# Adding the base rows by a diagonal product on TensorE instead of a GpSimd sum in the next block

### What does this kernel compute?

```python
S = S + eye(n)
R = S / clip(S.sum(axis=1, keepdims=True), 1e-12)
Z = zeros_like(X)
Xf, Xa = X, X
for s in range(2):
    A = _adj_from_feats(Xa, W1, W2, W3)   # softmax of the logits, cut to the top 0.9 of the mass
    Xf = R @ Xf
    Xa = A @ Xa
    Z = Z + (Xf @ U1s[s] + Xa @ U2s[s])
Y = X + Z
# then layernorm of Y (gamma, beta), the residual sum, a layernorm, and x @ weight of the next part
```

### What was edited?

The second 16 hops now end with the same diagonal product as the first 16: TensorE adds the diagonal matrix of rowsum times a tile of base, and ScalarE's scaling by 1/rowsum leaves the base rows themselves. ScalarE makes 16 more diagonal matrices, and 16 tiles of base are loaded during the step. In combine and support the load of base and the GpSimd sum are gone; VectorE adds hops and attended rows straight from the loaded tiles.

```diff
-def second_nucleus_step(nc, k, kH, kL, q_rows, Xa_next, addend_rows, hop_sums_out, hop_parts):
+def second_nucleus_step(nc, k, kH, kL, q_rows, Xa_next, addend_rows, base, hop_sums_out, hop_parts):
...
-                sp.dma_start(addend[m % 2][:], tile_rows(addend_rows, m)).then_inc(addend_in[m % 2], 16)
+                rows = tile_rows(addend_rows if m < NT else base, m % NT)
+                sp.dma_start(addend[m % 2][:], rows).then_inc(addend_in[m % 2], 16)
 
             def store_hop(m):
-                if m + 2 < NT:
+                if m + 2 < 2 * NT:
                     load_addend(m + 2)
...
                 for j in range(NT):
                     for n in range(PARTS):
-                        last = nc.tensor.matmul(out, k.AT[:, j, node * P:(node + 1) * P], k.X3[:, j, n, :], start=False,
-                                                stop=m >= NT and j == NT - 1 and n == PARTS - 1)
-                if m < NT:
-                    pe.wait_ge(addend_in[m % 2], 16 * (m // 2 + 1))
-                    pe.wait_ge(diagonal_ready, m + 1)
-                    last = nc.tensor.matmul(out, diagonal[:], addend[m % 2][:], start=False, stop=True)
-                last.then_inc(out_summed, 1)
+                        nc.tensor.matmul(out, k.AT[:, j, node * P:(node + 1) * P], k.X3[:, j, n, :], start=False,
+                                                stop=False)
+                pe.wait_ge(addend_in[m % 2], 16 * (m // 2 + 1))
+                pe.wait_ge(diagonal_ready, m + 1)
+                nc.tensor.matmul(out, diagonal[:], addend[m % 2][:], start=False, stop=True).then_inc(out_summed, 1)
...
-                if m + 1 < NT:
+                if m + 1 < 2 * NT:
                     make_diagonal(m + 1)
...
                 nc.scalar.activation(diagonal[:], k.ident[:], ACT.Copy,
-                                     scale=k.rowsum[:, m:m + 1]).then_inc(diagonal_ready, 1)
+                                     scale=k.rowsum[:, m % NT:m % NT + 1]).then_inc(diagonal_ready, 1)
...
-                for rows, buf in ((base, b_rows), (hops, h_rows), (raised, x_rows), (attended, a_rows)):
+                for rows, buf in ((hops, h_rows), (raised, x_rows), (attended, a_rows)):
                     sp.dma_start(buf[u][:], tile_rows(rows, t)).then_inc(tile_in[u], 16)
...
-        @block.gpsimd
-        def _(pool):
-            for t in range(NT):
-                u = t % RING
-                pool.wait_ge(tile_in[u], 64 * (t // RING + 1))
-                if t >= RING:
-                    pool.wait_ge(x3_ready, t - RING + 1)
-                nc.gpsimd.tensor_tensor(y[u][:], b_rows[u][:], h_rows[u][:], ALU.add).then_inc(added, 1)
-
...
-                dve.wait_ge(added, t + 1)
-                nc.vector.tensor_tensor(y[t % RING][:], y[t % RING][:], a_rows[t % RING][:], ALU.add).then_inc(whole, 1)
+                u = t % RING
+                dve.wait_ge(tile_in[u], 48 * (t // RING + 1))
+                if t >= RING:
+                    dve.wait_ge(x3_ready, t - RING + 1)
+                nc.vector.tensor_tensor(y[u][:], h_rows[u][:], a_rows[u][:], ALU.add).then_inc(whole, 1)
                 dve.wait_ge(whole, t + 1)
                 spread(t, 0)
```

More of the change, by code:

```diff
@@ L2054, in _, with combine_and_support @@
                 select(p)
-def combine_and_support(nc, k, raised, base, hops, attended, gamma, weight, x3):
+def combine_and_support(nc, k, raised, hops, attended, gamma, weight, x3):
     RING = 5
@@ L2064, in combine_and_support @@
     x_rows = [room.take(f"cs_x{u}", [P, D], F32) for u in range(RING)]
-    b_rows = [room.take(f"cs_b{u}", [P, D], F32) for u in range(RING)]
     h_rows = [room.take(f"cs_h{u}", [P, D], F32) for u in range(RING)]
@@ L2077, in combine_and_support @@
     tile_in = [nc.alloc_semaphore(f"cs_tile_in{u}") for u in range(RING)]
-    added = nc.alloc_semaphore("cs_added")
     whole = nc.alloc_semaphore("cs_whole")
@@ L2250, in build @@
                               L2_gnn_U2_1, base, None, None),
-        lambda: second_nucleus_step(nc, k, kH, kL, q_rows, Xa[1], x2U, hop_sums, hop_parts),
-        lambda: combine_and_support(nc, k, raised, base, hop_sums, Xa[1], L2_gnn_gamma, L3_gnn_weight, x3),
+        lambda: second_nucleus_step(nc, k, kH, kL, q_rows, Xa[1], x2U, base, hop_sums, hop_parts),
+        lambda: combine_and_support(nc, k, raised, hop_sums, Xa[1], L2_gnn_gamma, L3_gnn_weight, x3),
         lambda: sum_and_normalise(nc, k, "l3", x3, L3_gnn_bias, out, False),
```

### What did one profiled run look like?

One profiled execution on the slowest core, in us unless ns is written; L12 is line 12 of the kernel. 1 busy time (PEld: TensorE's weight loads), 2 busy tenths in 40 slices (PEclk: granted clock), 3 DMA queues, 4 the chain that ended last, 5 costly groups with the idle time before them and its releaser, 6 DMA issues. The chain is left out here.

```text
span 2681.6 us, 31711 instructions
## 1 busy us (share of the span) xinstructions
PE 2367.3 (88%) x12496; PEld 1525.6 (57%) x12496; DVE 1689.3 (63%) x2373; ACT 1238.6 (46%) x1671; POOL 342.2 (13%) x249
## 2 busy tenths in 40 slices
PE   8789599999669997996999799899995999995899
PEld 4568599999437785553555355444442444442377
DVE  6830399998474333436556112699999999842845
ACT  5520689997132131222223111556888888410342
POOL 0000033333017200000000000153320000001100
PEclk9889799999889998997999899899997999997999
DMA  8040222220126113220000111111103000004512
GB/s 314 18 195 1 84 85 85 85 85 29 48 80 222 64 44 122 95 77 28 20 19 19 64 55 51 45 62 36 36 20 115 17 18 16 20 16 154 195 41 90
DMA packets 83263, 192.42 MB, mean 72 GB/s; under 512 B 11153, under 2 KB 15249, under 8 KB 78737
## 3 DMA queue, kind: packets, MB, share of 16 engines
q1 hardware_dynamic: 80800, 186.12, 19.6%
q10 hardware_dynamic: 2304, 4.20, 0.4%
HBM read 126.84 MB, written 63.44 MB: 71 GB/s over the span
## 5 line engine op out<-in xcount | busy, mean ns | idle before, releaser
L600 PE MATMUL hd_ps<-hd_V,hd_B 128*128 128x198 bf16 x4096 | 359.6, 249 | 33.4 <-DVE hd_B L556 33.4
L600 PEld LDWEIGHTS hd_ps<-hd_V,hd_B 128*128 128x128 fp8e4 x4096 | 356.2, 98 | 36.8 <-DVE hd_B L556 20.7
L614 ACT ACTIVATE hd_B<-hd_s1b,steep_s 128x2048 fp8e4<-128x2048 f32 x176 | 334.8, 1988 | 31.1 <-PE hd_ps L600 27.8
L1667 PE MATMUL n_banks<-X,AT 128*128 128x512 bf16 x1536 | 337.4, 379 | 0.0
L1688 PE MATMUL n_banks<-X,n_WT 128*128 128x512 f32 x512 | 253.9, 648 | 36.0 <-ACT n_WT L1785 36.0
L1667 PEld LDWEIGHTS n_banks<-X,AT 128*128 128x128 fp8e4 x1536 | 150.5, 98 | 182.4 <-issue 1.9
L573 DVE TENSOR_SCALAR hd_B<-hd_s1b,minus_s 128x2048 fp8e4<-128x2048 f32 x80 | 146.5, 1896 | 142.1 <-DMA hd_s1b<-s_rows 142.1
L1382 PE MATMUL n_banks<-X,n_WT 128*128 128x512 f32 x512 | 229.7, 596 | 7.0 <-ACT n_WT L1421 7.0
L488 PE MATMUL lo_ps<-lo_V,AT 128*128 128x264 bf16 x1536 | 182.7, 281 | 25.1 <-ACT C L480 12.9
L1688 PEld LDWEIGHTS n_banks<-X,n_WT 128*128 128x128 f32 x512 | 102.8, 209 | 154.6 <-issue 133.7
L784 PE MATMUL l_ps<-l_X,l_slots 128*128 128x512 f32 x768 | 177.6, 394 | 6.6 <-DVE l_X L777 6.6
(11 more groups left out here) (266 smaller groups left out, 3565.2 us busy)
## 6 DMA issues: line engine op xcount, KB each, us to landing
raw<-in_adjT SPq DMA_DIRECT2D x16, 1024.0 KB, 6.3
hd_s1b<-s_rows SPq DMA_DIRECT2D x16, 1024.0 KB, 6.5
ns_raw<-in_adj SPq DMA_DIRECT2D x64, 256.0 KB, 2.9
values<-lo_V SPq DMA_DIRECT2D x16, 792.0 KB, 11.5
hd_V<-values SPq DMA_DIRECT2D x16, 792.0 KB, 4.4
l_rows<-x SPq DMA_DIRECT2D x32, 256.0 KB, 2.7
hop_parts<-n_parts SPq DMA_DIRECT2D x16, 384.0 KB, 2.5
X<-hop_parts SPq DMA_DIRECT2D x1, 6144.0 KB, 19.7
```

Source lines behind the costliest of these rows:

```text
L600: last = nc.tensor.matmul(ps[q][:, i // 2, (i % 2) * PARTS * BOTH:(i % 2 + 1) * PARTS * BOTH], B[h % 2][:, j, (q * QT + i) * P:(q * QT + i ...
L614: last = nc.scalar.activation(B[h % 2][:, j, :], s1b[h % 2][:], ACT.Sigmoid, bias=gat.steep_s2[:, j, h:h + 1], scale=STEEP, saturate=False)
L1667: last = nc.tensor.matmul(out, k.AT[:, j, node * P:(node + 1) * P], k.X3[:, j, n, :], start=False, stop=m >= NT and j == NT - 1 and n == P ...
```

### How long did it take before?

| what | value |
|---|---|
| time, median of 3 runs | 2680.32 us (2678.54 to 2683.79) |
| profiled execution, its own time | 2683.34 us |
| its span | 2681.6 us |
| TensorE busy | 2367.3 us (88%) |
| VectorE busy | 1689.3 us (63%) |
| ScalarE busy | 1238.6 us (46%) |
| GpSimd busy | 342.2 us (13%) |
| products of the hops (L1667), x1536 | 337.4 us, 379 ns each |
| DMA, whole kernel | 192.42 MB, mean 72 GB/s |

### What was predicted before the run?

VectorE and TensorE nearly fill the second nucleus step, TensorE alone its end; VectorE bounds combine and support. 1.3 + 1.8 - 1.35 - 0.7 - 1.2 - 5.5 = -5.65 us gives 2674.7 us, range 2670 to 2681 us.

### Faster or slower?

Run time stayed within half a per cent, down by 0.28%.

| what | before | after |
|---|---|---|
| time, median of 10 runs each | 2679.99 us (2677.64 to 2683.79) | 2672.97 us (2669.14 to 2675.69) |
| ratio | | 0.9972, 95% interval 0.9963 to 0.9981 |
| span of the profiled execution | 2681.6 us | 2670.3 us |
| mean granted clock of it | 0.944 | 0.953 |
| GpSimd busy | 342.2 us | 319.2 us |

The kernel is 7.0 us faster. Stretches of combine and support are counted from start to start: "to the last normalised tile" means to the start of the last normalising operation.

What follows compares the result with a forecast made beforehand.

Steps and rivals of the forecast that it cites:

- VectorE and GpSimd hold each other up: Combine and support: GpSimd's sums slow VectorE's first scaling operation by memory contention; removing them gains 5.5 us over 16 tiles.
- The start of the block: Combine and support, first tile: GpSimd sum and handover gone, 1.35 us; fewer bytes land tile 0 perhaps 0.7 us sooner.
- The wait at the third tile: Combine and support: VectorE's 1.21 us wait at the third tile should vanish with a quarter of the bytes, gaining 1.2 us.
- The price of a product: Second nucleus step: each added f32 product of 512 columns costs TensorE 7.03/16 = 0.43 us, plus a 0.39 us ScalarE operation.
- The bare end of the step: End of the second nucleus step, TensorE alone summing the last three hops: three added products paid in full, 1.3 us.
- The cost amid the search: Second nucleus step: ten added products run amid the search, where TensorE is not free; 1.8 us put down.
- slack that swallows the three products: Second nucleus step: three products before the last three hops fall into TensorE's 3.43 us wait on VectorE.

### Why was the prediction right, and where a term was off?

**The main cause.** The kernel became faster, 7.0 us at a ratio of 0.9972 (0.9963 to 0.9981), because the GpSimd sum left the block combine and support. There it had stood in front of VectorE once (1.36 us) and had held VectorE's scaling operations (4.7 us); these are 6.1 of the 8.6 us by which the block became shorter. The smaller rest goes with the load that is gone: with a fourth load put back and no GpSimd work the block was 2.0 us longer than in the changed kernel, and the kernel took 2675.93 us. The forecast was 2674.7 us, 5.65 us below the median of before that it had, with a range of 2670 to 2681 us; 2672.97 us lies in it. The direction and the place were right: with the block changed alone, the kernel took 2670.97 us against 2680.73, and the block, from first load to last normalised tile, took 84.7 us instead of 92.6; with the nucleus step changed alone it took 2680.97 us, no gain.

**VectorE and GpSimd hold each other up: right, 4.7 us where 5.5 were put down.** The prediction read the first scaling operation's 1164 ns beside its twin's 752 as contention with the GpSimd sums. Over all 16 tiles the two means were 975 and 820 ns, and 752 each after the change. That it is contention, and no effect of the loads, is shown by two runs: with a fourth load put back but no GpSimd, both operations kept 752 ns; with GpSimd sums that nobody waited for, started so that they meet the scaling operations, one of the two rose to 1369 ns in the mean, the kernel took 2678.82 us, and the stretch from first sum to last tile grew from 76.59 to 85.80 us. The same idle sums at a pace at which only two of 32 scaling operations met one cost 1.1 us, and the kernel stayed at 2672.48 us. The two engines do not share by halves: in the operations looked at, whichever started second waited. A scaling operation that began 0.26 us into a GpSimd sum took 1.63 us, and a GpSimd sum that began 0.06 us after a scaling operation took 1.59 us instead of 1.04. The Trainium skill, page "SBUF — State Buffer", section "Who interferes with whom", says just that: a VectorE instruction with two inputs in SBUF contends with a GpSimd one that reads SBUF, as an exclusive lock, and "Issue order, not op shape, decides who blocks." This case's traces agree, down to the BATCH_NORM_STATS2 operations with one input, which took 694 or 695 ns beside GpSimd and without it.

**The start of the block: gain of 3.3 us where 2.05 were put down.** The prediction put down 1.35 us for the sum ahead of the first tile and 0.7 for its bytes. Taken out were the GpSimd sum with its handover, 1.36 us as forecast, and a fourth of the first tile's bytes. The rest was 1.9 us instead of 0.7, but from first load to first sum the kernels with three loads differ among themselves (7.3 to 8.6 us), with the fourth load put back it was 8.1 us, and with the block as before, GpSimd sum and all, it was 9.5 us in one profile and 10.7 in another; so how much of the 1.9 is due to bytes stays open.

**The wait at the third tile: half right.** It was to vanish, 1.2 us. It fell from 1.21 to 0.54 us, and together with that of the second tile by 0.55 us, from 1.49 to 0.94. It had a load behind it and not the GpSimd sum alone: the fourth load put back made it 1.05 + 1.21 us.

These three make 8.5 of the 8.56 us by which the block became shorter (92.60 to 84.04 us, first load to start of the last normalising operation), against 8.75 in the forecast: right as a sum, by luck in part, as the contention and the wait were put too high by 0.8 and 0.65 us and the start too low by 1.2.

**The price of a product: the step that failed.** The prediction said that one more f32 product of 512 columns costs TensorE 7.03/16 = 0.43 us. But the trace writes such a product as two records: 16 records are eight products. With the change the three last hops went from 11.01 to 11.87 us each, 0.86 us a product. The bare end of the step lost 2.6 us, not 1.3. It could have been seen before: the first sixteen hops had 32 records of their sixteen diagonal products. That the total came out well all the same is luck: the clock, which the prediction did not count, gave back 2.5 us. The Trainium skill, page "FP8 and Floating Point Precision", section "TensorE Precision Notes", has "True FP32: 4 passes through PE array"; the trace agrees, since a bf16 product of the same shape took 10.52/48 = 0.22 us in those hops, about a fourth of 0.86.

**The cost amid the search: 1.8 us forecast, none measured, for a reason that was not foreseen.** The prediction put down 1.8 us for the ten products that run amid the threshold search. With the nucleus step changed alone the kernel's ratio to before was 0.9998 (0.9989 to 1.0007), though its end lost 2.6 us. What was seen to pay for that is TensorE's clock in the last two weighings. Before, TensorE had been idle for 3.43 us there and then ran its eight transposes in 1.97 us and the first eight records of products in 5.71; the granted clock was 0.50 (1.2 GHz) from 2377.30 to 2383.00 us and 1.00 from 2384 us on. With the products it was idle for 2.3 us and took 1.09 and 3.67 us, at 2.4 GHz, and the stretch was 2.5 us shorter. With the block changed and products in only the three hops just ahead, it was idle for 0.7 us and the 2.5 us came as well (25.43 us against 27.99 with none of the products); the kernel's time, 2671.72 against 2670.97 us, does not show it. The mean granted clock of 2375 to 2405 us was 0.89 before and 1.00 after. The Trainium skill, page "TensorE: Matmul & The Clock Gate", section "HAM oscillation — how this bites in real kernels", tells of waits between bursts of work that throw TensorE back to the low clock; these rows agree. Whether it was the shorter wait or the added work that kept the clock, no run separated at this place. At another place there is a hint that the wait is enough: in the kernel with the block changed alone TensorE waited 2.25 us after three hops without products, and its transposes then took 1.09 us. The forecast had counted the wait of 3.43 us as slack that swallows the three products. TensorE went on waiting for VectorE with them (2.30 us, 0.69 in two profiles), so it did; but the forecast had not asked what that wait did to the clock.

**What stays open.** In the search itself the other products and their ScalarE operations left no cost that stands out: from the first weighing to the last pair's transposes the five profiles with all the products took 536.4 to 540.5 us, those with none of them or with three 539.8 to 543.2. All records of the weighings' products together took 245.6 or 245.7 us in four of these five and 240.8 in the fifth, against 251.6 to 253.9 in the other three; 2.0 us of that belong to the last two weighings. That points to a better clock in the search too, but the search was not shorter by as much, and it is no steady effect of the code: at the same weighing, after the same wait of 2.11 us, the first eight records took 5.37 us before and 3.67 us with the block changed alone, whose nucleus step is the same. Whether the products help there cannot be settled from that. And the kernel in which GpSimd sums that nobody waited for met VectorE was 5.9 us slower than the changed one, where its block had grown by 9.2.

### What carries over to other kernels?

Before giving a small sum to GpSimd because it is idle, look at what VectorE does at the same time: here VectorE's scaling operations that met such a sum were held until it ended, and where VectorE sets the time of a block that is paid in full. Look for it as a mean that exceeds that of a twin of the same shape, and then in the timeline, because only the operations that meet are long. When pricing an operation by a row, divide by the operations, not by the records, and ask of every wait of TensorE that is to be filled or lengthened which of its clocks it will wake to.

### What did the runs show of the hardware that was not expected?

- A wait of 3.43 to 3.45 us ahead of TensorE's last weighings was followed by work at half the pace (1.97 us for eight transposes), waits of 0.69 to 2.30 us at the same place by the full one (1.09 us), in all eight profiles. Filling the wait with three products gave 2.5 us back, nearly the price of the three products at the end of the step.
- The length of a wait does not settle the pace alone. At one weighing of the search, in two profiles with the same code up to there, TensorE waited 2.34 and 2.35 us, and its first eight records took 3.67 us in one (the changed kernel) and 5.26 us in the other.
- Of two contending operations the one that starts 0.06 us earlier keeps its time; the loser carries the whole delay and hands it on to the next one: VectorE's second scaling operation took 1.41 us because GpSimd had been held by the first.
- TENSOR_SCALAR, with one tile as its input, was held too where it began within a GpSimd sum: 1.34 us instead of 0.55.
- Sixteen extra GpSimd sums, of which most fell on VectorE's one-input statistics, cost the kernel nothing that the runs can show (2672.48 us against 2672.97), and its block 1.1 us.
